# Two attention layers on one core: where the reciprocal of a head's sums stands on VectorE

## The edit

`work_behind` says whether VectorE has other work behind the reciprocal in a slot. Where slot t-1 has such work, the reciprocal of head t-1 stands in slot t between mask product and maxima; elsewhere, and always in slot 0, it stays behind the maxima.

```diff
+        def work_behind(t, b, project, finish):
+
+            table = table_of(b, project)
+            return bool(evacuated_at(t, b, project, True) or splits(t - 1, b) or project and t <= TOK
+                        or finish and t in (OUT_SLOTS[table][1] + 1, OUT_SLOTS[table][3] + 1)
+                        or any(in_slot(t, c, b, True, finish) for c in CTX_SLOTS[table]))
...
                 if attend:
                     apply_mask(t, b)
+                    if t >= 1 and work_behind(t - 1, b, project, finish):
+                        reciprocals(t - 1, b)
                     if finish and t == NU - 1:
                         batch_moments(before(b))
                     maxima(t, b)
                     if finish and t == NU - 1:
                         batch_variances(before(b))
                 for u, ub in unit_at(t, SUM_LAG, b, attend, finish):
-                    reciprocals(u, ub)
+                    if not (attend and t >= 1 and work_behind(t - 1, b, project, finish)):
+                        reciprocals(u, ub)
```

## The computation

```python
def attention(q, k, v, mask):
    scores = jnp.einsum('bhqd,bhkd->bhqk', q, k) / jnp.sqrt(jnp.float32(HD))
    scores = scores * mask - 10000.0 * (1.0 - mask)
    probs = jax.nn.softmax(scores, axis=-1)
    return jnp.einsum('bhqk,bhkd->bhqd', probs, v)
```

## The kernel as it stood

| | us |
|---|---|
| median of 3 runs | 1731.95 (1729.11 to 1735.84) |
| the profiled execution, its own time | 1735.56 |
| its span in the profile | 1733.8 |
| busy PE / DVE / ACT / POOL over the span | 1498.3 / 1311.1 / 1050.2 / 691.0 |

### Profiler output for the unedited kernel

The page is one execution under the profiler, slowest core; times in us unless marked ns, Lnnn a source line. Parts: engine busy times, 40 slices in busy tenths (PEclk is TensorE's granted clock), DMA queues, the critical chain, the costliest instruction groups (busy, mean ns, idle before and its releaser), DMA issues. The chain is left out here.

```text
span 1733.8 us, 37110 instructions
## 1 busy us (share of the span) xinstructions
PE 1498.3 (86%) x11072; PEld 1268.6 (73%) x11072; DVE 1311.1 (76%) x4152; ACT 1050.2 (61%) x3201; POOL 691.0 (40%) x643
## 2 busy tenths in 40 slices
PE   3699999988899998984899999996689889989995
PEld 3577777867777777763789999995667767777764
DVE  4889899978788888883766666654478888788886
ACT  2476676766666766671533434343477877777884
POOL 2454454534444444450000000002166656656674
PEclk9799999989999999996999999998799999999998
DMA  6423222353323333314100000002322222321220
GB/s 203 123 68 77 69 76 76 89 150 79 111 71 88 88 92 81 89 45 164 49 1 1 1 0 0 0 0 62 98 61 63 78 65 64 84 79 47 69 58 25
DMA packets 119886, 118.87 MB, mean 69 GB/s; under 512 B 25505, under 2 KB 100129, under 8 KB 119713
## 3 DMA queue, kind: packets, MB, share of 16 engines
q1 hardware_dynamic: 118944, 115.25, 24.0%
q0 software_dynamic: 768, 1.57, 0.3%
HBM read 40.19 MB, written 4.19 MB: 26 GB/s over the span
## 5 line engine op out<-in xcount | busy, mean ns | idle before, releaser
L502 POOL TENSOR_TENSOR prob<-prob,inv 128x512 f32<-128x512 f32 x256 | 286.5, 1119 | 391.5 <-DVE inv L844 391.5
L564 ACT ACTIVATE prob<-prob,neg_max 128x256 f32<-128x256 f32 x512 | 256.2, 502 | 178.3 <-DVE neg_max L861 177.9
L1282 POOL TENSOR_TENSOR gqa_prob<-gqa_prob,gqa_inv 128x512 f32<-128x512 f32 x256 | 272.6, 1075 | 206.0 <-DVE gqa_inv L1655 205.4
L1337 ACT ACTIVATE gqa_prob<-gqa_prob,gqa_neg_max 128x256 f32<-128x256 f32 x512 | 255.3, 500 | 104.6 <-DVE gqa_neg_max L1664 103.8
L861 DVE CUSTOM_DVE_ANT_0 prob<-prob,offset 128x256 f32<-128x256 f32 x512 | 221.0, 468 | 46.5 <-DVE prob L852 46.0
L1664 DVE CUSTOM_DVE_ANT_0 gqa_prob<-bank,gqa_masks 128x256 f32<-128x256 f32 x512 | 194.8, 416 | 39.8 <-PE bank L1433 32.7
L1444 PE MATMUL bank<-ident,gqa_prob 128*128 128x128 f32 x1024 | 164.9, 286 | 39.7 <-ACT gqa_prob_t L1330 30.3
L663 PE MATMUL bank<-ident,prob 128*128 128x128 f32 x1024 | 162.0, 283 | 35.7 <-ACT prob_t L557 33.8
L1909 ACT ACTIVATE mlp_lin<-bank,mlp_b_col 128x256 f32<-128x256 f32 x128 | 60.8, 475 | 214.8 <-DVE mlp_hid_lo L2005 112.8
L852 DVE TENSOR_TENSOR prob<-bank,masks 128x512 f32<-128x512 f32 x256 | 173.3, 677 | 19.4 <-PE bank L653 18.4
L92 PE MATMUL bank<-xt_hi,w_hi 128*128 128x256 f32 x512 | 151.1, 295 | 27.8 <-DVE xt_lo L817 21.3
(11 more groups left out here) (143 smaller groups left out, 4089.1 us busy)
## 6 DMA issues: line engine op xcount, KB each, us to landing
k_stack<-part_hi SPq DMA_DIRECT2D x256, 64.0 KB, 2.0
q_stack<-part_hi SPq DMA_DIRECT2D x240, 64.0 KB, 2.0
k_stack<-part_lo SPq DMA_DIRECT2D x128, 64.0 KB, 2.0
gqa_q_stack<-gqa_part_hi SPq DMA_DIRECT2D x128, 64.0 KB, 2.0
q_stack<-part_lo SPq DMA_DIRECT2D x120, 64.0 KB, 2.0
x<-in_x SPq DMA_DIRECT2D x8, 512.0 KB, 7.6
xn<-in_ctx SPq DMA_DIRECT2D x16, 256.0 KB, 3.1
mlp_w_raw<-in_L_xattn_w SPq DMA_DIRECT2D x4, 1024.0 KB, 8.0
```

What stands on the lines that cost most here:

```text
L502: nc.gpsimd.tensor_tensor(pr, pr, inv[:, u % PROBS, :].rearrange("p (t a) -> p t a", a=1) .broadcast_to([P, TOK, TOKENS]), ALU.mult).then_ ...
L564: ins = nc.scalar.activation(pr, pr, ACT.Exp, bias=neg_max[:, u % PROBS, h:h + 1], scale=-1.0, accum_out=sums[:, u % PROBS, h:h + 1])
L1282: nc.gpsimd.tensor_tensor(pr, pr, inv[:, u % PROBS, :].rearrange("p (t a) -> p t a", a=1) .broadcast_to([P, TOK, TOKENS]), ALU.mult).then_ ...
L1337: ins = nc.scalar.activation(pr, pr, ACT.Exp, bias=neg_max[:, u % PROBS, h:h + 1], scale=-1.0, accum_out=sums[:, u % PROBS, h:h + 1])
```

## Forecast, written ahead of the run

VectorE and TensorE, both nearly full in the attention layers, were taken as the bound. 147 us of holding, less 15 saved, some 25 of removed meetings and some 30 of idle time, gave +77 us: about 1810 us, range 1745 to 1865.

## On the chip

Slower: a run takes 6.9% more time than it did.

The changed kernel takes 1854.43 us (median of 4 runs, 1848.48 to 1858.67) against 1733.86 us for the kernel before (median of 4, with one run more than in the table above): ratio 1.0689, 95% interval 1.067 to 1.0707, or 120.6 us slower. Nearly the whole difference lies in the self and cross attention stage: its last maxima end at 777.4 us in the trace of before and at 897.6 us in that of after, 120.2 of the 123.1 us between the two spans.

What follows compares the result with a forecast made beforehand.

Steps and rivals of the forecast that it cites:

- Both VectorE and TensorE nearly full in the stage: In the two attention layers, VectorE and TensorE were taken as busy 620 and 644 of 720 us.
- The reciprocal in the gap is hidden: Between mask product and maxima on VectorE: small work there costs nothing, maxima still starting 0.87 us after the product's start.
- About 184 slots change: By the predicate, 11 slots of 16 change in a self batch and 12 in a cross batch, some 184 in all.
- Either the first or the second maxima held: In changed slots, GpSimd's multiply starts near the maxima's start; one of the two maxima stands for most of 1.04 us.
- 147 us of holding, at 0.8 us each: VectorE's maxima held by GpSimd's multiply: an estimated 0.8 us in each of 184 slots, 147 us.
- 25 us back for meetings that go away: Some 25 us off the cost: meetings with GpSimd that the change removes in light slots and in normalising steps.
- 30 us absorbed by VectorE's other idle time: Some 30 us off the cost, for idle VectorE time besides the gaps between mask product and maxima.
- The strongest way to the other side: Maxima and multiply starting together hardly hinder each other; half the saving reaches the end, 1724 us; chance of faster 0.11.
- the 15 us saved: VectorE sheds about 15 us: a pipelined reciprocal step of about 0.08 us in some 184 slots.

## Afterwards

### Why the forecast of a slower kernel was right in kind, and short in size

The change moves the reciprocal of a head's sums on VectorE from behind the row maxima to the gap between mask product and maxima, in 183 of 256 slots. It made the kernel 6.9% slower (1733.9 to 1854.4 us); the forecast was 77 us slower, about 1810 us, in a range from 1745 to 1865. **The main cause: the reciprocal releases GpSimd's multiply by 1/sum, which now starts within 0.09 us of the maxima's start (in 182 of the 183 slots). Maxima whose two operands lie in SBUF do not run beside it: they are held until it ends. They took 1.28 instead of 0.43 us, and all maxima together 371.6 instead of 221.0 us.** With the changed order kept and only the multiply held until the maxima were done, the maxima took 221.3 us and the kernel 0.9975 of the kernel before. With the changed order and a multiply over half the columns, held maxima took 0.86 us, and the kernel stood 38 us above before instead of 121. With the old order and the multiply held back until it met the maxima, these were busy 362.1 us.

The Trainium skill, page "SBUF — State Buffer", section "Who interferes with whom", states that a VectorE instruction with two SBUF inputs contends with a GpSimd instruction that reads SBUF, that one with at most one SBUF input doesn't (outside its two-port modes), and, of the two-port modes, that whoever issues first has the shared pair for the whole instruction. The traces agree. In the stage of the kernel before, 120 of 251 mask products, with one operand in a bank, ran beside the multiply for 0.3 us or more, and took 0.66 to 0.69 us as the others did. The maxima, with both operands in SBUF, ended 0.26 to 0.29 us behind the multiply whether it was 1.04 or 0.61 us long. And the order that is stated for the two-port modes shows here: where the multiply started first the first maxima waited, where it started second it was stretched.

Step by step:

- *Both VectorE and TensorE nearly full in the stage (620 and 644 of 720 us), so that what VectorE is held shows at the end: held.* VectorE was busy 137 us more, and the stage ended 120 us later.
- *The reciprocal in the gap is hidden: held.* With it the maxima started 0.85 to 0.89 us after the product's start in 170 of the 183 slots, as without it; in the other 13 the reciprocal waits there for ScalarE's exponentials, 3 us in all. The wait for the product fell by 32.3 us, but VectorE gains only the reciprocal's step of about 0.08 us in each slot: its idle time ahead of the maxima shrank by 15 to 16 us.
- *About 184 slots change: held, 183.*
- *Either the first or the second maxima held: held.* It was the first in 146 slots and the second in 36; only in the one left, whose multiply started 4.3 us after the maxima, were both at full speed.
- *147 us of holding, at 0.8 us each: too small.* In the changed slots the maxima took 169.3 us more than the 0.424 us that an undisturbed one takes. A plain meeting costs 0.83 to 0.85 us, and in 15 slots both maxima were held, with GpSimd's bias addition right behind its multiply.
- *25 us back for meetings that go away (maxima in light slots, normalising steps): near.* The maxima's excess before was 23.2 us, of which 4.4 stay; the second normalising steps fell from 34.5 to 23.6 us, 10.9 less. That is 29.7 us back. VectorE is held 139.6 us longer, where the forecast's terms made 122.
- *30 us absorbed by VectorE's other idle time: this step failed.* The forecast gave no reason for the size. That idle time, without the gap ahead of the maxima, is 52.2 us from 60 us to the last maxima before and 50.7 us after; 1.5 us were absorbed on balance. Some waits did shrink: for scores in their bank from 15.1 to 9.5 us, for ScalarE's `xt_hi` from 10.8 to 0.2. But the wait for ScalarE's `part_hi` grew from 15.6 to 28.0 us. `part_hi` starts from TensorE's projections, and TensorE and ScalarE in turn waited longer for VectorE (TensorE's matmuls for `value` 13.0 to 37.9 us and for `xt_lo` 19.1 to 31.8, ScalarE for maxima 178 to 312). That VectorE's lateness came back to it on this way is read from the waits; no run tests it.

The sum with measured terms: 139.6 less about 15 for the reciprocals, 1.5 absorbed and 3 us of weight splits that got shorter gives 120, as measured (120.6). Of the 44 us that the forecast lacked, 28 lie in the idle time and 18 in the holding, less the 3 of the weight splits. TensorE's granted clock fell too, from 0.96 to 0.91 in the stage; the sum leaves nothing for it, beyond what it may have done to the waits above, but no run takes it apart.

The strongest way to the other side (multiply and maxima hardly hinder each other, so that half of the 15 us saved reaches the end) has its condition met only where the two are kept apart: with the multiply held until the maxima were done the kernel gained 0.25%, 4 to 5 us.

### What to carry to other kernels

Ask of every moved instruction whom it releases, and what the released work will then run beside: here an instruction of 0.16 us that fitted into a gap started one of 1.04 us on another engine beside the work that it holds up in every slot. Place GpSimd's SBUF work beside VectorE instructions with an operand in a bank, and where an early reciprocal is wanted, let the multiply wait for the maxima as well. And don't subtract the idle time of an engine that is 86% busy from a cost put on it, unless what ends that idle time is independent of the engine: here only 1.5 of its 52 us took up some of the cost.

### What the runs showed of the hardware beyond expectation

A lead of a few hundredths of a microsecond decides who is held. Where the multiply started 0.02 to 0.05 us ahead, the first maxima waited; where it started 0.01 to 0.09 us behind, it was stretched from 1.04 to between 1.23 and 1.31 us, and the second maxima, which VectorE had ready right behind the first, waited for its end. So letting VectorE go first saves next to nothing: the second maxima took 1.25 us, and the meeting cost 0.83 us instead of 0.85. And the time held counts as busy in the profile: VectorE's busy time rose by 137 us over the stage with the same instructions, which reads like work and is waiting.
